# A macaron transformer kernel: ternary weight preparation moved into the first feed-forward block, software DMA queue, attention buffer rotation

### Which function is being tuned?

```python
def weight_quant(w):
    scale = 1.0 / jnp.clip(jnp.mean(jnp.abs(w)), 1e-05)
    return jnp.clip(jnp.round(w * scale), -1, 1) / scale
def act_quant(x):
    scale = 127.0 / jnp.clip(jnp.max(jnp.abs(x), axis=-1, keepdims=True), 1e-05)
    return jnp.clip(jnp.round(x * scale), -128, 127) / scale
def _L0_ffn_ref(x, w1, conv_w, conv_b, w2):   # hidden width 4096
    h = bit_linear(x, w1)                     # act_quant(x) @ weight_quant(w1).T
    h = silu(depthwise_conv1d(h, conv_w, conv_b))   # 3 taps along the tokens
    return bit_linear(h, w2)
x = x + 0.5 * _L0_ffn_ref(_layernorm(x), w1, conv_w, conv_b, w2)
x = x + _L0_attn_ref(_layernorm(x), W_qkv, W_o, b_o)   # softmax, 16 heads of 64
x = x + 0.5 * _L0_ffn_ref(_layernorm(x), w1, conv_w, conv_b, w2)
# layer 1: linear attention between two top-p expert blocks
```

### What was edited?

- Weight preparation is cut into steps that are emitted later. The first pass runs on ScalarE (`Abs` with an accumulator). The thresholds are sent out rather than the reciprocal. A load for slab k+2 is issued right behind step k. All these loads and stores are issued on GpSimd.
- All of `w1` and the first pass of `w2` (in half slabs) are emitted inside the first feed-forward block, after the token scales (`prep_pre`). The second pass of `w2` is emitted two half slabs for each `hc` of the first quarter's stage H (`prep_drain`).
- The one-column products for the left neighbour of a quarter are replaced by a copy of the last column of the quarter before (`Hl`).
- The maximum over the hidden width is taken in two halves, the first in the middle of stage H.
- Layer norm into float32 works in place.
- In the first attention loop, the buffer parity is that of the key half (`par = ktg`).

```diff
--- before.py
+++ after.py
@@ -176,7 +176,7 @@
         CST = Chain("cst", "sync")
         CR = Chain("crow", "sync")
         CW = [Chain("cw0", "sync"), Chain("cw1", "sync")]
-        CQ = [Chain("cq0", "sync"), Chain("cq1", "sync")]
+        CQ = [Chain("cq0", "gpsimd"), Chain("cq1", "gpsimd")]
         CG = [Chain("cg0", "gpsimd"), Chain("cg1", "gpsimd")]
         CDN = Chain("cdn", "gpsimd")
         wrot = [0]
@@ -293,86 +293,160 @@
         for e in ("vector", "scalar", "tensor", "gpsimd"):
             em.wait_only(e, [const_tag])
 
-        def prep_weight(wh, wqs, q_col, name):
-            with ExitStack() as pctx:
+        def prep_weight(wh, wqs, q_col, name, half, lazy):
+            pctx = ExitStack()
+            SW = 4 * 128 if half else DC * 128
+            NS = HC * 2 if half else HC
+            H = {}
+
+            def s_alloc():
                 psb = lambda n, s, d: pctx.enter_context(
                     nc.sbuf_tensor(uid(n), s, d))
-                slab = [psb(f"{name}sl", [128, DC * 128], F32)
-                        for _ in range(2)]
-                part = psb(f"{name}pp", [128, HC + 1], F32)
-                g8 = [psb(f"{name}g8", [128, DC * 128], I8) for _ in range(2)]
-                cons = [None, None]
-                for hc in range(HC):
...
-                    cons[b] = (Sdv, Sdv.c)
-                red("vector", part[:, HC:HC + 1], part[:, 0:HC], ALU.add,
-                    inc=Sdv)
...
-            return [gcons[0], gcons[1]]
-
-        w1_ready = prep_weight(w1h, wq1s, q1_col, "w1")
-        w2_ready = prep_weight(w2h, wq2s, q2_col, "w2")
+                g1 = dma(cwl[0], rowbuf.ap()[slot:slot + 1, 0:128]
+                         .rearrange("q (p m) -> q p m", p=128),
+                         H["part"][:, NS:NS + 1],
+                         wait=[(Sdv, Sdv.c), old])
+                g2 = dma(cwl[0], H["prow"][0:1, 0:128],
+                         rowbuf.ap()[slot:slot + 1, 0:128], wait=[g1])
+                red("vector", H["prow"][0:1, 128:129],
+                    H["prow"][0:1, 0:128], ALU.add, wait=[g2], inc=Sdv)
+                tsc("vector", H["prow"][0:1, 129:130],
+                    H["prow"][0:1, 128:129],
+                    1.0 / (HF * D), 1e-5, ALU.mult, ALU.max, inc=Sdv)
+                tsc("vector", H["prow"][0:1, 130:131],
+                    H["prow"][0:1, 129:130], 0.5, None, ALU.mult, inc=Sdv)
+                tsc("vector", H["prow"][0:1, 131:132],
+                    H["prow"][0:1, 129:130], -0.5, None, ALU.mult, inc=Sdv)
+                g3 = dma(cwl[0], rowbuf.ap()[slot:slot + 1, 128:131],
+                         H["prow"][0:1, 129:132], wait=[(Sdv, Sdv.c)])
+                st["q"] = dma(cwl[0], q_col[:, 0:1],
+                              bass.AP(rowbuf, slot * T + 128,
+                                      [[0, 128], [1, 1]]), wait=[g3])
+                dma(cwl[0], H["thp"][:, 0:1],
+                    bass.AP(rowbuf, slot * T + 129, [[0, 128], [1, 1]]))
+                st["th"] = dma(cwl[0], H["thp"][:, 1:2],
+                               bass.AP(rowbuf, slot * T + 130,
+                                       [[0, 128], [1, 1]]))
+                rowslot["tags"][slot] = st["th"]
+
+            def s_p2(k):
+                b = k % 2
+                if k == 0:
+                    load(NS)
+                    load(NS + 1)
+                w0 = [ltags[NS + k], gcons.get(b)]
+                if k < 2:
+                    w0.append(st["th"])
+                tsc("vector", H["g8"][b][:, :], H["slab"][b][:, :],
+                    H["thp"][:, 0:1], None, ALU.is_ge, wait=w0, inc=Sdv)
+                tsc("vector", H["slab"][b][:, :], H["slab"][b][:, :],
+                    H["thp"][:, 1:2], None, ALU.is_le, inc=Sdv)
+                tt("vector", H["g8"][b][:, :], H["g8"][b][:, :],
+                   H["slab"][b][:, :], ALU.subtract, inc=Sdv)
+                cons[b] = (Sdv, Sdv.c)
+                if half:
+                    hc, hf = k // 2, k % 2
+                    wdst = wqs.ap()[hc, :, hf * 512:(hf + 1) * 512]
+                else:
+                    wdst = wqs.ap()[k, :, :]
+                gcons[b] = dma(CQ[b], wdst, H["g8"][b][:, :],
+                               wait=[(Sdv, Sdv.c)])
+                qtags.append(gcons[b])
+                if k + 2 < NS:
+                    load(NS + k + 2)
+
+            def s_end():
+                st["done"] = [qtags[-2], qtags[-1],
+                              (cwl[0].sem, cwl[0].sem.c),
+                              (cwl[1].sem, cwl[1].sem.c)]
+
+            st["pctx"] = pctx
+            if lazy:
+                steps.append(s_alloc)
+            else:
+                s_alloc()
+            for k in range(NS):
+                steps.append(lambda k=k: s_p1(k))
+            steps.append(s_fin)
+            for k in range(NS):
+                steps.append(lambda k=k: s_p2(k))
+            steps.append(s_end)
+            return qtags, st, steps
+
+        w2q, w2st, w2steps = prep_weight(w2h, wq2s, q2_col, "w2",
+                                         True, False)
+        w1q, w1st, w1steps = prep_weight(w1h, wq1s, q1_col, "w1",
+                                         False, True)
+
+        def prep_pre():
+            cut = w2steps[:2 * HC + 1]
+            del w2steps[:2 * HC + 1]
+            while w1steps or cut:
+                if w1steps:
+                    w1steps.pop(0)()
+                if cut:
+                    cut.pop(0)()
+            w1st["pctx"].close()
+
+        def prep_drain(n=2):
+            for _ in range(n):
+                if w2steps:
+                    w2steps.pop(0)()
 
         def emit_ln(xln, keep=None):
             with ExitStack() as lctx:
                 lsb = lambda n, s, d: lctx.enter_context(
                     nc.sbuf_tensor(uid(n), s, d))
                 scr = lsb("ln_scr", [128, 2 * T], BF16)
-                u_tmp = lsb("ln_u", [128, T], F32)
+                inplace = xln.dtype == F32
                 r_bc = lsb("ln_rbc", [128, T], F32)
                 mr_bc = lsb("ln_mrbc", [128, T], F32)
+                u_tmp = mr_bc if inplace else lsb("ln_u", [128, T], F32)
                 with ExitStack() as pctx:
                     sum_ps = pctx.enter_context(
                         nc.psum_tensor(uid("ln_ps1"), [1, T], F32))
@@ -434,14 +508,16 @@
                 bcast_tok(r_tok, NT, r_bc[:, :])
                 b2 = bcast_tok(mr_tok, NT, mr_bc[:, :])
                 for dc in range(DC):
-                    tt("vector", u_tmp[:, :], x_sb[:, dc * T:(dc + 1) * T],
+                    u = xln[:, dc * T:(dc + 1) * T] if inplace \
+                        else u_tmp[:, :]
+                    tt("vector", u, x_sb[:, dc * T:(dc + 1) * T],
                        r_bc[:, :], ALU.mult,
                        wait=[b2] if dc == 0 else (), inc=Sdv)
-                    tt("vector", xln[:, dc * T:(dc + 1) * T], u_tmp[:, :],
+                    tt("vector", xln[:, dc * T:(dc + 1) * T], u,
                        mr_bc[:, :], ALU.subtract, inc=Sdv)
             return Sdv.c
 
-        def ffn_l0():
+        def ffn_l0(pre=None, drain=None):
             with ExitStack() as fctx:
                 fsb = lambda n, s, d: fctx.enter_context(
                     nc.sbuf_tensor(uid(n), s, d))
@@ -475,8 +551,11 @@
                     recip("vector", s_tok, amax_tok, inc=Sdv)
                     tsc("vector", s_tok, s_tok, 127.0, None, ALU.mult,
                         inc=Sdv)
+                    if pre:
+                        pre()
                     tsc("vector", sv_tok, amax_tok, q1_col[:, 0:1],
-                        1.0 / 127.0, ALU.mult, ALU.mult, inc=Sdv)
+                        1.0 / 127.0, ALU.mult, ALU.mult,
+                        wait=[w1st["q"]], inc=Sdv)
                     bcast_tok(s_tok, NT, s_bc[:, :])
                     b2 = bcast_tok(sv_tok, NT, sv_bc[:, :])
                     for dc in range(DC):
@@ -496,11 +575,13 @@
                 t1tmp = fsb("t1tmp", [128, QT], F32)
                 yconv = fsb("yconv", [128, QT], F32)
                 xi2 = fsb("xi2", [128, QT], I8)
+                Hl = [fsb("hlsv", [128, HC], F32) for _ in range(2)]
                 xsc2 = [fsb("xsc2", [128, QT], BF16) for _ in range(2)]
                 s2_bc = fsb("s2bc", [128, QT], F32)
                 sv2_bc = fsb("sv2bc", [128, QT], F32)
                 amax2p = fsb("am2p", [128, QT], F32)
                 slab_cons = [Spe.c, Spe.c]
+                memset("vector", Hl[0][:, :], 0.0, wait=guard(), inc=Sdv)
                 for q in range(NQ):
                     qoff = q * QT
                     with ExitStack() as hctx:
@@ -515,7 +596,8 @@
                                 slg[g % 2][:, :],
                                 wq1s.ap()[g * 4:(g + 1) * 4, :, :]
                                     .rearrange("a p b -> p a b"),
-                                wait=list(w1_ready) + [(Spe, Spe.c)] +
```

(90 more changed lines are left out.)

### What did one profiled run look like?

The page is one execution under the profiler, slowest core; times in us unless marked ns, Lnnn a source line. Parts: engine busy times, 40 slices in busy tenths (PEclk is TensorE's granted clock), DMA queues, the critical chain, the costliest instruction groups (busy, mean ns, idle before and its releaser), DMA issues.

```text
span 7809.9 us, 54752 instructions; the slowest of 8 cores (7792.5 to 7809.9 us)
## 1 busy us (share of the span) xinstructions
PE 3240.4 (41%) x14776; PEld 1279.3 (16%) x14776; DVE 2722.2 (35%) x3889; ACT 1574.2 (20%) x2160; POOL 191.4 (2%) x304
## 2 busy tenths in 40 slices
PE   0001255655245444444444441556554343445254
PEld 0000022222011111111111110222221111121011
DVE  2333655455411122122112136554554123132221
ACT  0000012111015445544554510121110000000000
POOL 0000000000000000000000000000000000000000
PEclk9999577877676566667667685778776787866688
DMA  4242021222100000000000000212220100100101
GB/s 147 90 133 72 33 64 47 89 68 62 33 9 5 5 9 6 3 9 9 5 4 9 5 13 33 65 47 86 68 62 20 33 11 16 14 3 6 33 11 54
DMA packets 144167, 290.62 MB, mean 37 GB/s; under 512 B 30182, under 2 KB 45574, under 8 KB 139270
## 3 DMA queue, kind: packets, MB, share of 16 engines
q0 software_dynamic: 102080, 164.84, 8.3%
q1 hardware_dynamic: 41800, 122.29, 4.9%
HBM read 229.01 MB, written 17.25 MB: 32 GB/s over the span
## 4 chain that ended last, share of the span: by engine, by line
PE 28%; DVE 26%; ACT 18%; DMA 17%; issue 9%; DVEq 1%; ACTq 1%; SPq 0%; POOLq 0%; POOL 0%
ACT aE L243 10%; PE Ops L199 6%; PE meps L199 3%; PE Hps L199 3%; DVE am2p L232 3%; DVE t1tmp L219 3%; DVE yconv L219 3%; DVE aden L237 3%; ACT aqk L243 2%; DMA w1sl<-w1h 2%; DMA w2sl<-w2h 2%; ACT atmp L243 2%; PE aqkps L199 2%; PE aA L199 2%; ACT ysilu L243 2%
## 5 line engine op out<-in xcount | busy, mean ns | idle before, releaser
L199 PE MATMUL Hps<-xsc,slg 128*128 128x1 bf16 (+1 forms) x5120 | 695.6, 283 | 561.9 <-ACT ysilu L243 329.8
L243 ACT ACTIVATE aE<-aA 128x1024 bf16<-128x1024 f32 x512 | 524.3, 1024 | 643.6 <-PE aA L199 568.1
L199 PE MATMUL Ops<-xsc,slg 128*128 128x512 bf16 x2048 | 484.6, 389 | 157.7 <-DVE xi L205 103.4
L199 PE MATMUL aA<-aKp,aQp 64*128 64x512 bf16 x1024 | 311.3, 601 | 502.9 <-ACT aE L243 488.0
L199 PEld LDWEIGHTS Hps<-xsc,slg 128*128 128x128 bf16 x5120 | 332.9, 105 | 927.5 <-issue 763.2
L243 ACT ACTIVATE atmp<-Hps,cbsb,cwsb 128x512 f32<-128x512 f32 x256 | 199.0, 778 | 1194.8 <-DVE Hps L253 610.0
L219 DVE SCALAR_TENSOR_TENSOR t1tmp<-Hps,cwsb,atmp 128x511 f32<-128x511 f32 (+1 forms) x512 | 247.8, 484 | 482.6 <-ACT atmp L243 455.2
L243 ACT ACTIVATE ln_scr<-x_sb 128x2048 bf16<-128x2048 f32 x48 | 91.7, 1910 | 1536.3 <-DVE x_sb L205 1317.1
L199 PE MATMUL meps<-mxln,mew 128*128 128x512 bf16 x1024 | 254.8, 393 | 315.0 <-DVE mh L205 150.5
L199 PE MATMUL asps<-aQ,aK 65*128 65x512 bf16 x1024 | 336.5, 416 | 105.6 <-DMA aQ<-rowbuf 105.6
L205 DVE TENSOR_TENSOR ad<-ad,aacc 128x1 f32<-128x1 f32 x512 | 81.4, 159 | 747.4 <-ACT aE L243 747.4
(11 more groups left out here) (164 smaller groups left out, 3822.6 us busy)
## 6 DMA issues: line engine op xcount, KB each, us to landing
slg<-wq1s POOLq DMA_DIRECT2D x64, 1024.0 KB, 5.4
slg<-wq2s POOLq DMA_DIRECT2D x64, 1024.0 KB, 5.4
w1sl<-w1h SPq DMA_DIRECT2D x64, 512.0 KB, 3.7
w2sl<-w2h SPq DMA_DIRECT2D x64, 512.0 KB, 3.6
x_sb<-x SPq DMA_DIRECT2D x8, 1024.0 KB, 5.0
out<-x_sb SPq DMA_DIRECT2D x8, 1024.0 KB, 4.0
ln_rbc<-rowbuf SPq DMA_DIRECT2D x6, 1024.0 KB
ln_mrbc<-rowbuf SPq DMA_DIRECT2D x6, 1024.0 KB
```

What stands on the lines that cost most here:

```text
L199: tp=tile_position: e.matmul(o, l, r, start=a, stop=b, tile_position=tp),
L243: s=scale, a=accum: e.activation(o, i, f, bias=b, scale=s, accum_out=a),
```

### How fast was the old version?

| | us |
|---|---|
| median of 3 runs | 7812.93 (7805.5 to 7815.49) |
| profiled execution | 7811.6 |
| its span on the slowest core (core 4) | 7809.9 |
| PE / DVE / ACT / POOL busy | 3240.4 / 2722.2 / 1574.2 / 191.4 |

### What was expected?

Weight preparation was taken to hold up everything. From 7813 us, 330 net (440 earlier, 110 more in stage H), 130 for attention and 10 for small changes came off: about 7345 us, 8 in 10 between 7250 and 7480.

### Did it help?

Change in run time: -5.4%.

| | before | after |
|---|---|---|
| median, us | 7811.31 (8 runs) | 7387.87 (8 runs, 7378.64 to 7419.26) |
| ratio | | 0.9459, 95% interval [0.9445, 0.9473] |
| span of the profiled slowest core | 7809.9 | 7389.4 |

What follows compares the result with a forecast made beforehand.

Steps and rivals of the forecast that it cites:

- Weight preparation in front of everything: Both passes over the weights ahead of layer norm: moved later, the 861 us point (layer norm and token maxima done) comes 440 us earlier.
- 330 net of the cost below: Preparation and first stage H together: 440 us earlier against +110 us in stage H, net -330 us.
- The first passes: First passes of w1 and half of w2, on ScalarE beside layer norm: 1.5 x 90 us from near 105, to about 245.
- The spread of the scale: Between the first passes and the second pass of w1: the scale takes 12 us.
- The second pass of w1: Loads issued ahead, bound by VectorE (about 3 us) or traffic (estimated 5 us a slab): 32 x 5 = 160 us, to about 420.
- Stage H of the first quarter: Each of 32 chunks, a strict ScalarE and VectorE turn of 4.05 us, gets two half slabs, about 3.4 us of VectorE: +110 us.
- First attention loop: ScalarE idles 1.30 us instead of 0.20 once in each of 8 x 16 query tiles; the other buffer gives about -130 us.
- The small changes in the feed-forward blocks: Removed one-column products lie mostly under the 4.05 us turn, and the split maximum still stands in it: -10 us.
- The rival: GpSimd issues in order, so each preparation step pays a full landing: 11 us a slab, about 7825 us; slower was given 0.03.

### Why was the prediction right, and where its terms were off?

The forecast was 7345 us in a range of 7250 to 7480; measured were 7387.87, a ratio of 0.9459. It summed three gains and one cost.

- **Weight preparation in front of everything, forecast at 440 us earlier to the token scales: 460 measured** (861 to 401 us on core 4). Its parts are now known. The main cause of the slow second pass was where its load stood: behind the store of the slab before, which waits for that slab's arithmetic, so that nothing ran during its landing. With only that moved in the kernel before, the time fell by 227 us and a slab from 7.2 to 3.7 us. The changed kernel does it too, but on GpSimd's queue, with another weight's loads between and half slabs of w2; its own passes, measured as a block in front of layer norm, start layer norm only 142 us earlier (median of the eight cores; 150 on core 4). The place of the block gave the rest: behind the token maxima instead of in front of layer norm it gained 103 us, by running the first passes beside layer norm and token maxima, and the second pass of w2 in stage H instead of in the block gained another 82 us. 142 + 103 + 82 = 327 us, against a forecast of 330 net of the cost below.
- **Inside that block terms were off and cancelled, which is luck.** The first passes, forecast to end at 245 us, ended near 213: the core moved 246 GB/s, against 187 in a first pass before. ScalarE computes them now, and two weights load in turn; which of the two did it was not run apart. The spread of the scale, forecast at 12 us, took 37 (last slab of w1 at 213, first operation of its second pass at 250, core 7): it is a chain of DMAs of a few bytes, two before the mean and four behind it, and each waits for the one before. The second pass of w1 was forecast at 160 us, 5 a slab from an estimate of traffic, and took 156. That is 4.5 a slab for the first 31, at 194 GB/s where 246 had just been reached, so that traffic did not set it; what did was not shown. The last slab came 17 us later, because the sum for w2's scale stood in front of it on VectorE and waited for its own chain of small DMAs.
- **Stage H of the first quarter, forecast at +110 us: +130 measured** (core 4; 128 by the medians). In this stage VectorE and ScalarE work strictly in turn on each chunk. The mechanism was right: VectorE's operations for two half slabs stand in that turn. They cost 3.74 us a chunk, not 3.4, which makes 120; half of the maximum, 14 us, moved into that stage and 13 came off the work behind it. What the forecast did not see is why the place is good nevertheless: those half slabs take 6.0 us a pair when they stand alone, because a ring of store, load and landing is longer than their arithmetic.
- **First attention loop, forecast at -130 us: 135 measured** with only the parity of the buffers put back. A stall of 1.10 us times 8 times 16 is 141; the count and the price were read from one row and a loop bound. This was the surest term.
- **The small changes in the feed-forward blocks, forecast at -10 us: wrong in sign.** The step that failed is that removing products hidden under the turn gives time back. A chunk took 4.05 us with them and 4.06 without, and they were replaced by a copy on VectorE for which ScalarE's next operation waits; with the products put back and the copy out the kernel is 30 us faster (with about 16 either way), of which the traces place 9. With the maximum in one piece the time moved by 9 us, inside its uncertainty, but the traces have the blocks 11 us shorter. Outside the first quarter's stage H the feed-forward blocks of the changed kernel are 8 and 14 us longer (medians of the eight cores); the copy and the split account for about 16 of these 22. The rest is open, and so is why layer 1, whose code is the same, is 7 us longer; no run isolated it.

Together, by the medians of the eight cores: -328 for the preparation and the first stage H, -134 for attention, +22 for the other feed-forward work and +7 for layer 1, -433. The measured -423 is that of the slowest core, which in the profiled executions is 11 us above the median before and 23 us after.

The rival, that every step would pay a full landing as before and end at 7825 us, did not happen: the second pass of w1 paced at 4.5 us a slab. A part of it is true of the half slabs, which is worth 82 us when nothing hides it, and of the spread of the scale, where each small DMA does pay its full landing.

### What carries over to other kernels?

In a queue that works in order, the load of the next slab must be issued before anything that waits for the arithmetic of the current one; two buffers alone are no prefetch. Look at when the load of a slab is issued against when it is used: moving it was worth 227 us here, more than half of the 423 that all changes gave together. With the buffer line of attention (135 us) two small edits would come to an estimated 362 us, if they add up; they were not run together without the rest.
Work that is bound by the latency of its own small transfers is best put where another chain leaves idle time between its steps, even if its arithmetic then stands in that chain; and a double buffer must be rotated by the index that changes in each step, not by the outer one.
When work is taken off an engine that has time to spare, nothing comes back, and what replaces it can cost: the kernel with eight hidden products a chunk was no slower, but 30 us faster, than the one with a copy in their place (9 by the traces). Nor does splitting a reduction help if both halves stand in the same turn.

### What did the runs show of the hardware?

The mean granted TensorE clock fell from about 0.747 to 0.716 although the kernel became faster. The windows tell why: where hardly any matmul has run yet the record says 1.00 (60 to 720 us before, with two matmuls in it), while in the idle stretch from 213 to 393 us of the kernel after, which follows layer norm's matmuls, it says 0.50, the lower level of 1.2 GHz. From the token scales to the end the mean on core 4 is 0.72 in both kernels (0.94 before that point in the kernel before, 0.62 after), and with the preparation in front of layer norm again the mean of the span is 0.745. The mean over a span is then no sign of slower matmuls.

VectorE waited 24.3 us for the broadcast of layer norm's two rows beside the loads of the first passes, where it had waited 11.2 us in the kernel before: the price of the overlap, and small against the 103 us that the place of the block gained.

A transfer's time depends little on its size here: loads of 256 KB took 3.1 us from issue to landing and loads of 512 KB 4.1 (medians of one trace), and the six dependent transfers of a few bytes that spread the scale of w1 took 25 us, from 221.1 to 246.6 us, with 1.6 us of arithmetic and its hand-over between them.
